# Mixture 1: owners and coefficients copied beside the rows' buffers, and expert 7 begun before expert 6's outputs, its tiles reversed

**Profile.** One profiled execution on the slowest core, in us unless ns is written; L12 is line 12 of the kernel. 1 busy time (PEld: TensorE's weight loads), 2 busy tenths in 40 slices (PEclk: granted clock), 3 DMA queues, 4 the chain that ended last, 5 costly groups with the idle time before them and its releaser, 6 DMA issues. The chain is left out here.

```text
span 1738.6 us, 21365 instructions
## 1 busy us (share of the span) xinstructions
PE 1529.9 (88%) x7082; PEld 1224.0 (70%) x7082; DVE 855.7 (49%) x1577; ACT 564.7 (32%) x1088; POOL 459.4 (26%) x464
## 2 busy tenths in 40 slices
PE   3778789879999996996899898999997999789678
PEld 1434588759999775774677674888896887477567
DVE  8889555554322236225546541454446160665543
ACT  4830221421111201443564551423233231243331
POOL 5999000311110101232212210312113100144541
PEclk9999899989999998996999899999998999899879
DMA  2032300320010003008020002401001000134666
GB/s 67 12 71 41 96 25 1 101 93 25 3 53 1 0 1 107 25 1 215 3 74 1 25 1 62 109 36 41 9 1 57 1 26 1 50 89 142 125 136 143
DMA packets 88627, 89.91 MB, mean 52 GB/s; under 512 B 47104, under 2 KB 59266, under 8 KB 88403
## 3 DMA queue, kind: packets, MB, share of 16 engines
q1 hardware_dynamic: 81168, 80.42, 16.1%
q0 software_dynamic: 7360, 8.17, 3.0%
HBM read 53.84 MB, written 30.77 MB: 49 GB/s over the span
## 5 line engine op out<-in xcount | busy, mean ns | idle before, releaser
L1696 PE MATMUL ps<-mix_split,mix_hid 128*125 128x512 f32 (+1 forms) x780 | 193.3, 408 | 10.2 <-issue 5.6
L1696 PE MATMUL ps<-graph_w,graph_xt 128*125 128x512 f32 x720 | 176.8, 404 | 16.8 <-issue 12.3
L1696 PEld LDWEIGHTS ps<-mix_split,mix_hid 128*125 128x125 f32 (+1 forms) x780 | 150.6, 194 | 48.1 <-issue 6.2
L1696 PEld LDWEIGHTS ps<-graph_w,graph_xt 128*125 128x125 f32 x720 | 136.0, 190 | 51.4 <-issue 12.5
L237 POOL TENSOR_SCALAR local_hot<-iota,lcol 125x125 bf16<-125x125 int16 x228 | 153.5, 693 | 17.6 <-POOLq L124 17.6
L254 DVE TENSOR_SCALAR code_hot<-iota,gcol 125x500 bf16<-125x500 int16 x450 | 144.7, 395 | 21.4 <-PE ps L281 21.0
L1696 PE MATMUL ps<-mix_y,mix_split 128*128 128x416 f32 (+1 forms) x792 | 152.5, 352 | 1.3 <-ACT routed_spare L2302 1.3
L1696 PEld LDWEIGHTS ps<-mix_y,mix_split 128*128 128x128 f32 x792 | 148.3, 188 | 4.0 <-ACT routed_spare L2302 1.6
L1504 PE MATMUL ps<-attention_probs,attention_v 125*128 125x250 f32 (+3 forms) x352 | 132.1, 459 | 0.5
L281 PE MATMUL ps<-code_hot,local_hot 125*125 125x500 bf16 x450 | 116.6, 400 | 5.2 <-DVE code_hot L254 4.2
L1557 ACT ACTIVATE attention_probs<-ps 125x250 f32<-125x250 f32 (+3 forms) x176 | 74.1, 431 | 99.5 <-PE ps L1490 54.2
(11 more groups left out here) (399 smaller groups left out, 2487.5 us busy)
## 6 DMA issues: line engine op xcount, KB each, us to landing
mix_raw<-in_L_ffn_W SPq DMA_DIRECT2D x16, 512.0 KB
mix_raw<-in_L_ffn_w SPq DMA_DIRECT2D x16, 512.0 KB, 5.3
adj<-counts SPq DMA_DIRECT2D x25, 218.8 KB
adj<-turned_counts SPq DMA_DIRECT2D x1, 5468.8 KB
sorted_rows<-attention_empty SPq DMA_DIRECT2D x10, 521.0 KB, 7.4
routed_taken<-sorted_rows SPq DMA_DIRECT2D x5, 1042.0 KB, 5.2
turned_counts<-graph_other SPq DMA_DIRECT2D x20, 218.8 KB
first_nat<-in_L_gnn_Ws_neigh SPq DMA_DIRECT2D x3, 1024.0 KB
```

The costliest lines, as they stand in the source:

```text
L1696: ins = nc.tensor.matmul(ps, l, r, start=(k == 0), stop=(k == len(pairs) - 1))
```

**Timings so far.**

| what | value |
|---|---|
| time, median of 3 runs | 1738.76 us (1737.9 to 1740.13) |
| time of the profiled execution | 1740.4 us |
| its span in the profile | 1738.6 us |
| mean granted TensorE clock | 0.95 of full |
| busy: TensorE, VectorE, ScalarE, GpSimd | 88%, 49%, 32%, 26% of the span |
| this mixture's gate begins at | 1515.2 us of the span |

**Computes.**

```python
sel_logits, expert_idx = jax.lax.top_k(flat @ router_w, K)          # K = 2
weights = jax.nn.softmax(sel_logits, axis=-1)
...
slot = jnp.arange(se.shape[0]) - offsets[se]                         # place of a token in its expert's list
keep = slot < cap
expert_inputs = jnp.zeros((E, cap, Hc)).at[se, slot].set(flat[st], mode='drop')
h = jax.nn.gelu(jnp.einsum('ech,ehf->ecf', expert_inputs, w1) + b1[:, None, :])
out = jnp.einsum('ecf,efh->ech', h, w2) + b2[:, None, :]
gathered = out[se, slot_c] * sw[:, None]
combined = jnp.zeros((n, Hc)).at[st].add(gathered)
...
x = x + combined
```

**Patch.** VectorE copies the row numbers and this expert's coefficients out of `taken` into small tiles `who` and `share` (`take_owners`); the multiplications and the indirect adds read those, and a buffer of rows is loaded anew once its rows are turned and the two copies made. The loads of rows stand one place earlier in the queue's order. The first sparse expert's rows are turned before the bias tiles. The matmuls that count the tokens stand ahead of expert 0's fifth hidden tile instead of behind its sixth, and VectorE assigns the seats between its third and fourth hidden tile. Two of expert 7's six hidden tiles are made between expert 6's hidden tiles and its outputs, and expert 7 goes through the tokens from the last tile to the first, as do the reload of the totals and the stores. The diff leaves out only the new semaphore's name in the list of names.

```diff
--- before.py
+++ after.py
@@ -1059,7 +1059,11 @@
 SLOT_TILES = CAPACITY // 128
 NOWHERE = 65536.0
 NOBODY = 256
-RELOADS = [(0, 4), (4, 4), (8, 2)]
+RELOADS = [(8, 2), (4, 4), (0, 4)]
+BACK_STORES = [(6, 4), (3, 3), (1, 2), (0, 1)]
+BACK_TILES_HID = [(f, c0, n) for c0, n in reversed(COLS) for f in range(2)]
+AHEAD = 2
+COUNT_AT = 4
 KEYS = [(0, 512), (512, 512), (1024, N - 1024)]
 QUERIES = [(0, 4), (4, 4), (8, 2)]
 HEADS = 8
@@ -1996,12 +2000,12 @@
         made += T
         for t in range(T):
             slot["dense", dense[e] + t] = len(slot)
+    for k in range(KC):
+        slot["turn", k] = len(slot)
     dense["bias"] = made
     made += T
     for t in range(T):
         slot["dense", dense["bias"] + t] = len(slot)
-    for k in range(KC):
-        slot["turn", k] = len(slot)
     for i, e in enumerate(SPARSE):
         for k in range(KC) if i + 1 < len(SPARSE) else ():
             slot["turn", KC * (i + 1) + k] = len(slot)
@@ -2034,6 +2038,8 @@
         self.y = sb(ctx, "y", [128, 2, KC, CAPACITY], F32R)
         self.results = sb(ctx, "results", [128, SLOT_TILES, D])
         self.places = sb(ctx, "places", [P, 2, T], I32)
+        self.who = sb(ctx, "who", [128, 2, SLOT_TILES], I32)
+        self.share = sb(ctx, "share", [128, 2, SLOT_TILES])
 
 
 def stage_routed_experts(c, m, h, w1_d, w2_d, b2_d, sorted_rows, totals, store):
...
@@ -2074,6 +2080,11 @@
         def nth(e):
             return e - FIRST
 
+        def hidden_tiles(e):
+            if e in SPARSE:
+                return list(enumerate([(0, 0, CAPACITY), (1, 0, CAPACITY)]))
+            return list(enumerate(BACK_TILES_HID if e in BACK_DENSE else HID_TILES))
+
         def weights_free(e):
 
             return (out_made, SLOT_TILES * (nth(e) + 1)) if e in SPARSE else (eo_made, DENSE_BEFORE[e] + T)
@@ -2089,9 +2100,8 @@
                 i = nth(e)
                 if i >= 2:
 
-                    sp.wait_ge(added, 16 * SLOT_TILES * (i - 1))
                     sp.wait_ge(rows_turned, KC * (i - 1))
-                    sp.wait_ge(result, SLOT_TILES * (i - 1))
+                    sp.wait_ge(copied, 2 * (i - 1))
                 sp.dma_start(h.taken[:, i % 2], sorted_rows[CAPACITY * e:CAPACITY * (e + 1)].rearrange("(s p) d -> p s d", p=128)).then_inc(
                     taken[i % 2], 16)
 
@@ -2104,10 +2114,11 @@
             sp.wait_ge(eo_out, DENSE_BEFORE["bias"] + T)
             for rows in SPANS:
                 sp.dma_start(totals[0:N].rearrange("(t p) d -> p t d", p=P)[rows], c.x[rows]).then_inc(kept, 16)
-            for e in range(4, EXPERTS):
+            take_rows(FIRST + 2)
+            for e in range(FIRST + 2, EXPERTS):
                 load_weights(e)
-                if e in SPARSE:
-                    take_rows(e)
+                if e + 1 in SPARSE:
+                    take_rows(e + 1)
 
             sp.wait_ge(added, 16 * SLOT_TILES * len(SPARSE))
             for k, (t0, n) in enumerate(RELOADS):
@@ -2119,11 +2130,11 @@
                 sp.wait_ge(taken[par], 16 * ((len(SPARSE) + 1 - par) // 2))
             for k in range(len(RELOADS)):
                 sp.wait_ge(reloaded[k], 32)
-            for t0, n in STORES:
-                sp.wait_ge(eo_out, DENSE_BEFORE[last] + t0 + n)
+            for t0, n in BACK_STORES:
+                sp.wait_ge(eo_out, DENSE_BEFORE[last] + T - t0)
                 for rows in SPANS:
                     sp.dma_start(store[rows, t0:t0 + n], c.x[rows, t0:t0 + n]).then_inc(stored, 16)
-            sp.wait_ge(stored, 32 * len(STORES))
+            sp.wait_ge(stored, 32 * len(BACK_STORES))
 
         @block.gpsimd
         def _(pool):
@@ -2141,7 +2152,7 @@
                 for k in range(SLOT_TILES):
                     pool.wait_ge(result, SLOT_TILES * i + k + 1)
                     nc.gpsimd.indirect_dma_start(
-                        totals, bass.IndirectOffsetOnAxis(ap=h.taken[:, i % 2, k, D:D + 1].bitcast(I32), axis=0), h.results[:, k, :],
+                        totals, bass.IndirectOffsetOnAxis(ap=h.who[:, i % 2, k:k + 1], axis=0), h.results[:, k, :],
                         None, compute_op=ALU.add).then_inc(added, 16)
 
             nc.gpsimd.iota(expert, [[0, T], [1, 8]], base=0, channel_multiplier=0,
@@ -2180,6 +2191,12 @@
                 kind, k = IN_ROUTED_SLOT[before]
                 pe.wait_ge({"dense": eo_out, "turn": y_low, "out": result}[kind], k + 1)
 
+            def count():
+                pe.wait_ge(selected, 1)
+                flat = both.rearrange("p t e -> p (t e)")
+                nc.tensor.matmul(c.ps[0:P, 3, 0:80], upper, flat, start=True, stop=True)
+                nc.tensor.matmul(c.ps[0:P, 4, 0:80], c.ones[0:P, 0:P], flat, start=True, stop=True).then_inc(counted, 1)
+
             def turn_coefficients():
 
                 pe.wait_ge(gelued, 6)
@@ -2188,16 +2205,18 @@
                         ins = nc.tensor.transpose(c.ps[0:8, k, j * P:(j + 1) * P], m.coef[:, t0 + j, :], c.ident[0:P, 0:P])
                     ins.then_inc(turned, 1)
 
-            def hidden(e):
+            def hidden(e, first=0, last=len(HID_TILES)):
                 pe.wait_ge(split_low, 2 * e + 1)
                 if e in SPARSE:
                     tiles = [(0, 0, CAPACITY), (1, 0, CAPACITY)]
                     y = [h.y[:, part] for part in range(2)]
                     pe.wait_ge(y_low, KC * (nth(e) + 1))
                 else:
-                    tiles, y = HID_TILES, m.y
-                for q, (f, c0, n) in enumerate(tiles):
+                    tiles, y = BACK_TILES_HID if e in BACK_DENSE else HID_TILES, m.y
+                for q, (f, c0, n) in list(enumerate(tiles))[first:last]:
                     at = HID_BEFORE[e] + q
+                    if e == 0 and q == COUNT_AT:
+                        count()
                     if at < 3:
 
                         pe.wait_ge(logits_out, q + 1)
@@ -2212,13 +2231,14 @@
 
             def outputs(e):
                 pe.wait_ge(split_low, 2 * e + 2)
-                for t in range(T):
-                    if t in (0, 3, 6):
-
-                        pe.wait_ge(hid_low, HID_BEFORE[e] + (2, 4, 6)[t // 3])
+                for k in range(T):
+                    t = T - 1 - k if e in BACK_DENSE else k
+                    if k in (0, 3, 6):
+
+                        pe.wait_ge(hid_low, HID_BEFORE[e] + (2, 4, 6)[k // 3])
                     if e == 0 and t == TURN_AT:
                         turn_coefficients()
-                    at = DENSE_BEFORE[e] + t
+                    at = DENSE_BEFORE[e] + k
                     wait_for_slot("dense", at)
                     split_product(nc, c.ps[0:P, bank("dense", at), :],
                                   [[m.hid[:, part, f, t * P:t * P + P] for part in range(2)] for f in range(2)],
@@ -2255,30 +2275,26 @@
                     ins = nc.tensor.transpose(c.ps[0:P, 7, 8 * t:8 * t + 8], m.lt[:, t * P:t * P + P], c.ident[0:8, 0:8])
             ins.then_inc(gated, 1)
             hidden(0)
-            pe.wait_ge(selected, 1)
-            flat = both.rearrange("p t e -> p (t e)")
-            nc.tensor.matmul(c.ps[0:P, 3, 0:80], upper, flat, start=True, stop=True)
-            nc.tensor.matmul(c.ps[0:P, 4, 0:80], c.ones[0:P, 0:P], flat, start=True, stop=True).then_inc(counted, 1)
-
             pe.wait_ge(weighted, 1)
             outputs(0)
             hidden(1)
             outputs(1)
+            turn_rows(FIRST)
             pe.wait_ge(bias_split, 3)
             for t in range(T):
                 at = DENSE_BEFORE["bias"] + t
                 wait_for_slot("dense", at)
                 nc.tensor.matmul(c.ps[0:P, bank("dense", at), :], m.weights_k[:, t * P:t * P + P], m.biases_k[:, :], start=True,
                                  stop=True).then_inc(eo_made, 1)
-            turn_rows(FIRST)
             for e in SPARSE:
                 hidden(e)
                 if e + 1 in SPARSE:
                     turn_rows(e + 1)
+                else:
+                    hidden(e + 1, 0, AHEAD)
                 sparse_outputs(e)
-            for e in BACK_DENSE:
-                hidden(e)
-                outputs(e)
+            hidden(last, AHEAD)
+            outputs(last)
 
         @block.scalar
         def _(act):
@@ -2291,8 +2307,8 @@
                 for half in halves:
                     nc.scalar.activation(m.split[:, par, 0, half], m.raw[:, par, half], ACT.Copy).then_inc(split_high, 1)
 
-            def take_hidden(e):
-                for q, (f, c0, n) in enumerate([(0, 0, CAPACITY), (1, 0, CAPACITY)] if e in SPARSE else HID_TILES):
+            def take_hidden(e, first=0, last=len(HID_TILES)):
+                for q, (f, c0, n) in hidden_tiles(e)[first:last]:
                     at = HID_BEFORE[e] + q
                     act.wait_ge(hid_made, at + 1)
                     if at >= 2:
@@ -2302,7 +2318,7 @@
                     nc.scalar.activation(gelu, c.ps[:, at % 3, 0:n], ACT.Gelu_apprx_tanh,
```

(49 more changed lines are left out.)

**Effect.** Change in run time: -1.3%.

The changed kernel takes 1715.74 us in the median of 4 runs (1714.4 to 1717.28), against 1738.33 us for the kernel before, also of 4 runs; the ratio is 0.9869 with a 95% interval of 0.9853 to 0.9884. The profiled execution took 1716.71 us with a span of 1715.0 us and a mean granted clock of 0.955. The execution profiled before was 23.6 us longer in its span.

The account below looks back on a forecast made before the run. The wait for the next expert's rows, not TensorE, was taken to bound the sparse experts. Savings of 19 + 5 + 1.5 + 6 = 31.5 us gave about 1707 us; predicted 1706 us, range 1697 to 1717.

Parts of the forecast that it names:

- 19 us for this: Three intervals between outputs of experts 2 to 5: loading rows an expert ahead removes the row wait, 3 x 6.3 us.
- about 17.3 us an expert: Sparse experts' new pace, set by VectorE's low parts of hidden tiles colliding with GpSimd's weight split.
- The forecast's alternative for about 1716 us: Sparse experts: closer transfers stretch the adds, intervals stay near 20 us; no separate chance given.
- 5 us from the earlier count: Before expert 0's outputs: counting two tiles earlier removes most of a 4.08 us wait, with better granted clock behind it.
- 1.5 us from turning the first rows ahead of the bias tiles: Front of the stage: turning the first rows before the bias tiles hides some 1.5 us.
- the step that failed: End: a third of expert 7's hidden work fills the gap before expert 6's outputs, which run faster; about 6 us.

**Why the time fell by 22.6 us and not by the 32 forecast.**

**The main cause.** The kernel fell from 1738.33 to 1715.74 us chiefly because the load of each expert's rows no longer waits for the adds of the expert that had the buffer before. Over three intervals between the outputs of sparse experts that took 17.8 us off (71.09 to 53.26 us). With the loads alone put back to their old place and waits, the intervals returned to 25.9, 23.7 and 24.0 us, and the ratio to the kernel before rose from 0.9869 to 0.9973, about 18 us. The forecast had 19 us for this, from the same mechanism.

**What came in place of the row wait.** The forecast expected about 17.3 us an expert, set by VectorE's low parts of the hidden tiles beside GpSimd's weight split. The intervals were 18.7, 17.7 and 16.9 us, each closed by the end of the second low part, 1.16 to 1.17 us after the split's. One of these low parts took up to 4.65 us; with the split held until they were done, each took 0.69 to 0.72 us and the intervals fell to 16.3, 15.1 and 13.6 us. That step was right, and shown. The collision is the end of one chain on GpSimd, four adds and then the split: from the first add of an expert to the next outputs it took 13.13, 13.12 and 13.09 us in the three intervals, and 13.07 in the one interval of the kernel before that had no wait for rows. The intervals differ by what passes before it, 5.55, 4.53 and 3.84 us from the outputs' start to the first add. The 5.55 us are expert 2's, whose first add waits for the copy of `x` into `totals`; in the kernel before it waited for VectorE's results instead. The forecast did not name that wait. The Trainium skill's GPSIMD Engine Reference, section "Key points", has GpSimd share its SBUF interfaces with VectorE and contend with instructions that have two SBUF inputs; the trace agrees, as these low parts have two, and VectorE's low parts of the rows, which read one input from PSUM, took 2.48 us for four both beside the split and without it. The forecast's alternative for about 1716 us, adds stretched by closer transfers and intervals near 20 us, gave nearly the measured time for the wrong reason: no interval reached 20 us, and an add took GpSimd some 1.55 us before and after.

**The front.** Forecast were 5 us from the earlier count and 1.5 us from turning the first rows ahead of the bias tiles. With the count alone put back, the stretch from the gate to expert 2's outputs was 93.9 us instead of 86.5, so the count is worth 7.4 us: the wait of 4.08 us, 2.7 us in the 24 matmuls behind it (8.45 us at a granted clock of 0.66 of full, 5.73 us at 1.00), and a wait of 0.55 us in expert 1's outputs. The other 0.8 us of this stretch (94.7 us in the kernel before, 93.9 with the count put back) go to the rows turned early and to what else stands there, half of what was forecast. The mechanism was right, but the count brought half as much again as forecast; that these 2.4 us made up for a third of the miss at the end was luck.

**The end: the step that failed.** The forecast took 6 us off the last part, as two of expert 7's hidden tiles fill TensorE's wait ahead of expert 6's outputs. It assumed that TensorE goes on setting the end, as it did in the kernel before, where the chain of waits ends in 35.95 us of its matmuls. From expert 5's outputs to the end the kernel before took 57.65 us, and the changed one 59.3. TensorE was done sooner only to wait: expert 6's adds land 15.9 us after its outputs begin, the totals are then reloaded, and expert 7's outputs, whose banks are freed only by adds to reloaded tiles, stood 2.73 us; behind that came the stores, all at once. Without the reload the same part took 51.5 us, 6.1 us below the kernel before, which is the forecast's 6 us; the kernel took 0.9814 of the time before instead of 0.9869. With expert 7's tiles back behind expert 6's outputs it took 0.9858, the same as with them ahead, and there TensorE's work was the end of the chain again. So the path from expert 6's outputs by adds, reload and stores has about the length that TensorE's work had before, and the tiles made ahead shortened the one that then no longer counted.

By the profiles the terms are -17.8, -7.4, -0.8 and +1.6 us, together -24.4, against a forecast of -19, -5, -1.5 and -6. The stretch ahead of the stage, which the change does not touch, was 0.8 us longer in this execution, which leaves the 23.6 us between the two profiled spans; the medians are 22.6 us apart.

What stays open: removing the collision of split and low parts brought 8.2 us in three intervals, but 6.5 us of them were lost again before expert 6's outputs, where the adds of the experts before and expert 7's weight split came last. Which order of GpSimd's work is best for both was not tried. Nor was it tried how much of the main gain the shorter waits of the loads give without their earlier place in the queue, or what the reversed order of expert 7's tiles does by itself.

**What to carry to other kernels.**

When a buffer is held only for a few words in it, copy the words out and the load of the next contents can go early: here two copies of about 0.15 us each let loads start an expert sooner. Before pricing work moved into an engine's idle time, follow the other chain to the end as well: adds, reload and stores were about as long as TensorE's work, so a gain of 6 us on TensorE came to nothing. And look for one instance in the old trace where the wait to be removed is already absent; the pace there (17.5 us) told the new pace of the loop (18.7, 17.7 and 16.9 us).

**What the hardware showed that was not expected.**

VectorE's copy of the 128x4 row numbers, 0.15 us by itself, took up to 1.70 us beside GpSimd's weight split. This is the kernel whose split comes after the hidden tiles' low parts, on the timeline of VectorE and GpSimd:

```profile
1617.57 4.71 POOL L2144 TENSOR_TENSOR mix_split<-mix_raw,mix_split 128x1024 fp32r<-128x1024 f32 x2 [3.40 <-DVE mix_hid L2419]
...
1620.61 1.70 DVE L2446 COPY routed_who<-routed_taken 128x4 int32<-128x4 int32 x1 [0.74 <-issue]
...
1632.54 2.47 DVE L2436 TENSOR_TENSOR routed_y<-ps,routed_y 128x512 fp32r<-128x512 f32 x4
...
1632.71 4.77 POOL L2144 TENSOR_TENSOR mix_split<-mix_raw,mix_split 128x1024 fp32r<-128x1024 f32 x2 [1.47 <-DVE mix_hid L2419]
...
1635.96 1.54 DVE L2446 COPY routed_who<-routed_taken 128x4 int32<-128x4 int32 x1 [0.95 <-issue]
```

The four low parts of rows, with an input from PSUM, are as fast as ever beside the split, and the small copy behind them is not: both copies end with the split, to 0.03 us. Moved away from the low parts, the split hit the new copies. In the changed kernel one of the five copies of row numbers, expert 2's, met a split too and took 0.93 us; the other four took 0.15 to 0.16 us.

A short wait of TensorE cost more than its length. In the changed kernel the 24 matmuls of an expert's outputs took 5.81 us behind a wait of 0.47 us, 7.34 us behind one of 2.23, and 8.09 us behind one of 5.52. The granted clock while they ran was 1.00 of full, the upper of its two levels (2.4 GHz), behind the shortest wait, and 0.77 and 0.68, a part of the time at the lower level (1.2 GHz), behind the longer ones. Clock times length is 5.7, 5.6 and 5.4 us, so the lower clock accounts for the longer times. These are the three stretches (bounds, their length, busy time of each engine with its instructions, granted clock, DMA share, GB/s):

```profile
1602.40:1608.10 5.70, 5.66 (x25) 4.64 (x26) 4.60 (x9) 1.16 (x3) 0.11 (x1) 1.00 0.98 282
1638.70:1646.00 7.30, 7.23 (x25) 5.80 (x26) 4.67 (x9) 0.00 (x0) 3.08 (x2) 0.77 0.62 166
1621.10:1629.00 7.90, 7.88 (x24) 6.31 (x25) 4.71 (x9) 0.00 (x0) 3.04 (x2) 0.68 0.70 238
```
